# A top-k threshold search on VectorE with other operands for its comparison: low and step in place of a scaled trial value

**Profiler page.** How to read it: one execution, slowest core, us unless ns; L and a number is a source line. 1 busy time by engine, 2 the same in 40 slices (tenths; PEclk the granted TensorE clock), 3 DMA queues, 4 the chain that set the end, 5 groups by cost and what they waited for, 6 DMA issues and landing times.

```text
span 596.8 us, 24264 instructions
## 1 busy us (share of the span) xinstructions
PE 460.9 (77%) x9741; PEld 368.7 (62%) x9741; DVE 448.1 (75%) x2307; ACT 308.4 (52%) x1573; POOL 93.7 (16%) x200
## 2 busy tenths in 40 slices
PE   2000466644888999999999999999999999978762
PEld 2000355532667977887887787688678768866641
DVE  4999898987788768768867865875786697567543
ACT  4149866637346545644554563455455346434423
POOL 2050000003111003200600410140041014002002
PEclk9999998556655555555555555555555555555555
DMA  8304200000000000000000000000000000000000
GB/s 307 151 1 140 72 2 1 2 2 0 1 4 3 4 3 3 4 5 10 4 3 13 4 3 13 3 4 3 12 3 4 13 3 4 3 13 2 4 10 9
DMA packets 8329, 12.58 MB, mean 21 GB/s; under 512 B 764, under 2 KB 6936, under 8 KB 8216
## 3 DMA queue, kind: packets, MB, share of 16 engines
q1 hardware_dynamic: 8072, 10.50, 5.1%
q10 hardware_dynamic: 144, 0.52, 0.3%
HBM read 9.98 MB, written 1.05 MB: 18 GB/s over the span
## 4 chain that ended last, share of the span: by engine, by line
PE 66%; DVE 16%; ACT 11%; issue 4%; POOL 1%; DMA 1%; SPq 1%; ACTq 0%; DVEq 0%; POOLq 0%
PE pk L902 37%; PE psA L805 8%; PE psA L747 7%; PE psA L677 4%; DVE hpart L1310 3%; ACT w_d L484 2%; ACT wq L484 2%; PE psB L681 2%; ACT cnt_sb L493 2%; PE psB L784 2%; PE psB L862 1%; ACT rrow L612 1%; ACT zrow L614 1%; DVE pk L1305 1%; PE psB L773 1%
## 5 line engine op out<-in xcount | busy, mean ns | idle before, releaser
L902 PE MATMUL pk<-hpart,whi 128*128 128x4 f16 (+1 forms) x5120 | 226.9, 167 | 0.0
L902 PE MATMUL pk<-hpart,wlo 128*128 128x4 f16 x3072 | 187.0, 168 | 23.9 <-DVE hpart L1310 18.5
L902 PEld LDWEIGHTS pk<-hpart,wlo 128*128 128x128 f16 x3072 | 142.7, 105 | 92.3 <-DVE hpart L1310 89.3
L902 PEld LDWEIGHTS pk<-hpart,whi 128*128 128x128 f16 x5120 | 195.8, 103 | 0.0
L612 ACT ACTIVATE rrow<-pk 128x8 f32<-128x8 f32 x256 | 46.0, 180 | 139.0 <-PE pk L902 137.1
L1305 DVE TENSOR_TENSOR_SCAN pk<-rrow,pk 128x24 f32<-128x24 f32 x256 | 54.2, 212 | 70.4 <-ACT rrow L612 58.7
L614 ACT ACTIVATE zrow<-pk 128x8 f32<-128x8 f32 x256 | 46.2, 180 | 63.1 <-PE pk L902 63.1
L1310 DVE TENSOR_TENSOR_SCAN hpart<-zrow,pk 128x24 f16<-128x24 f32 x256 | 52.1, 204 | 31.6 <-ACT pk L616 31.0
L677 PE MATMUL psA<-onesb,hit 128*128 128x1 bf16 x512 | 30.5, 169 | 53.9 <-DVE hit L1052 53.8
L805 PE MATMUL psA<-x1buf,wih 128*128 128x128 f32 x192 | 65.2, 452 | 0.9 <-DVE pk L1211 0.8
L677 PEld LDWEIGHTS psA<-onesb,hit 128*128 128x128 bf16 x512 | 23.8, 107 | 59.0 <-issue 51.3
(11 more groups left out here) (225 smaller groups left out, 759.1 us busy)
## 6 DMA issues: line engine op xcount, KB each, us to landing
w_g<-in_L_ffn_w_gate_dram SPq DMA_DIRECT2D x2, 1024.0 KB, 5.6
w_u<-in_L_ffn_w_up_dram SPq DMA_DIRECT2D x2, 1024.0 KB, 6.8
w_d<-in_L_ffn_w_down_dram SPq DMA_DIRECT2D x2, 1024.0 KB, 7.5
xs<-in_x_dram SPq DMA_DIRECT2D x4, 256.0 KB, 5.8
out_dram<-res SPq DMA_DIRECT2D x32, 32.0 KB, 1.6
whh<-in_L_cond_W_hh_dram SPq DMA_DIRECT2D x1, 768.0 KB, 9.7
wih<-in_L_cond_W_ih_dram SPq DMA_DIRECT2D x1, 768.0 KB, 10.9
cond_bc<-in_cond_dram ACTq DMA_DIRECT2D x1, 512.0 KB, 5.0
```

The costliest lines, as they stand in the source:

```text
L902: mm = nc.tensor.matmul(o, lhsT, rhs, start=False, stop=(last is not None and k == KC - 1), skip_group_check=True)
```

**Starting point.**

| group in the trace | operands | count | mean ns of one |
|---|---|---|---|
| compare, L1052 | 128x512 bf16 from int16, a number and a [128,1] operand | 128 | 350 |
| decide, L1059 | 128x2, PSUM and SBUF in | 64 | 159 |
| rebase, L1066 | 128x2, two numbers | 60 | 159 |
| L1316, TENSOR_SCALAR in the GRU | 128x8 in PSUM, one number | 256 | 165 |
| L1258, TENSOR_TENSOR in the second feed-forward | 128x256, one input in PSUM | 32 | 410 |

**Task.**

```python
def _L0_cond_ref(emb_s, emb_t, attention_weights, k):
    adj = emb_s * emb_t
    att = jax.nn.softmax(attention_weights, axis=-1) * (1.0 / np.sqrt(n).astype(np.float32))
    adj = adj * att
    adj = adj.at[:, diag, diag].set(-jnp.inf)
    flat = adj.reshape(g, n * n)
    _, idx = jax.lax.top_k(flat, k)
    out = jnp.zeros((g, n * n), dtype=adj.dtype).at[rows, idx].set(1.0)
...
x = x + _L0_ffn_ref(_L0_cond_ref(fside_BxSx1_0, cond_2048[:, None, :], x, 2560), w_gate, w_up, w_down)
x = x + _L1_ffn_ref(_L1_cond_ref(cond_2048, x, W_ih, W_hh, b_ih, b_hh), ...)
```

**Change tried.** The trial value is now kept as two [128, 1] values per batch. `compare` subtracts `low` from the keys and tests against `sg`, where it multiplied the keys by a constant and tested against `try_at`; both of its scalars are now [128, 1] operands. `decide` takes a step from a table, `stepv`, as a [128, 1] operand and no longer adds `base`. `lower` (SCALAR_TENSOR_TENSOR with a [128, 1] operand from `nhalf`) stands where `rebase` (TENSOR_SCALAR with two numbers) stood, 64 of them for 60. GpSimd writes the two tables with 32 memsets of one column. The hunks that only rename buffers and semaphores and set their first values are left out.

```diff
@@ -344,6 +346,9 @@
             nc.gpsimd.memset(meanf[:, :], 1.0 / (I * H)).then_inc(const_ok, 1)
             for t, value in ((c_mean, 1.0 / I), (c_eps, 1e-6), (c_down, 2.0 ** -4), (c_up, 16.0)):
                 nc.gpsimd.memset(t[:, :], value).then_inc(const_ok, 1)
+            for n in range(16):
+                nc.gpsimd.memset(stepv[:, n:n + 1], 2.0 ** (15 - n)).then_inc(const_ok, 1)
+                nc.gpsimd.memset(nhalf[:, n:n + 1], -2.0 ** (14 - n)).then_inc(const_ok, 1)
             pool.wait_ge(const0, 3)
             nc.gpsimd.affine_select(out=ident[:, :], in_=ident[:, :], compare_op=ALU.not_equal, fill=1.0, base=0,
                                     pattern=[[-1, P]], channel_multiplier=1).then_inc(const0, 1)
@@ -701,7 +706,7 @@
                     for b in range(B):
                         mm = nc.tensor.transpose(pk[2 * j + c][:, b * P:(b + 1) * P], xs[:, b, j, c * P:(c + 1) * P], ident[:, :])
             mm.then_inc(xT_ps, 1)
-            pe.wait_ge(const_ok, 12)
+            pe.wait_ge(const_ok, 44)
             for s in range(2):
                 for n in range(32):
                     count(32 * s + n, n % 2, hit_ok, 64 * s + 2 * n)
@@ -976,8 +981,8 @@
                 dve.wait_ge(x_in[b], 16)
                 v.tensor_reduce(nrmax[:, b, :], xs[:, b, :, :], AX.X, ALU.max, negate=True).then_inc(nrmax_ok, 1)
             for s in range(2):
-                v.memset(base[s][:, :], -0.5).then_inc(base_ok, 1)
-                v.memset(try_at[s][:, :], 0.0).then_inc(try_ok, 1)
+                v.memset(low[s][:, :], 0.0).then_inc(low_init, 1)
+                v.memset(sg[s][:, :], 0.0).then_inc(sg_ok, 1)
 
             dve.wait_ge(cond_in, 16)
             dve.wait_ge(cols_ok, 1)
@@ -1002,7 +1007,7 @@
             for b in range(B):
                 dve.wait_ge(flip_ok, b + 1)
                 v.tensor_tensor(key[:, b, :], flat(adj[:, b, :, :]).bitcast(I32), flip[:, b, :], ALU.bitwise_xor).then_inc(key_ok, 1)
-            dve.wait_ge(const_ok, 12)
+            dve.wait_ge(const_ok, 44)
             for b in range(B):
                 dve.wait_ge(key_ok, b + 1)
                 halves = key[:, b, :].bitcast(I16)
@@ -1044,46 +1049,47 @@
 
             def search(s, keys):
 
-
                 def compare(p, b):
 
                     if b % 2 == 0:
-                        dve.wait_ge(try_ok, p * 2 + (32 * s + 1 + b // 2))
-                    v.tensor_scalar(hit[:, b, :], keys[:, b, :], 2.0 ** (p - 16), try_at[s][:, b:b + 1],
-                                    ALU.mult, ALU.is_ge).then_inc(hit_ok, 1)
+                        dve.wait_ge(sg_ok, p * 2 + (32 * s + 1 + b // 2))
+                    v.tensor_scalar(hit[:, b, :], keys[:, b, :], low[s][:, b:b + 1], sg[s][:, b:b + 1],
+                                    ALU.subtract, ALU.is_ge).then_inc(hit_ok, 1)
+
+                def lower(p, g):
+
+                    two = slice(2 * g, 2 * g + 2)
+                    dve.wait_ge(hit_ok, p * 4 + (64 * s + 2 * g + 2))
+                    v.scalar_tensor_tensor(low[s][:, two], low[s][:, two], nhalf[:, p:p + 1], sg[s][:, two],
+                                           ALU.add, ALU.add).then_inc(low_ok, 1)
 
                 def decide(p, g):
                     two = slice(2 * g, 2 * g + 2)
-                    dve.wait_ge(base_ok, 30 * s + 2 * p + (g + 1 if p else 2))
+                    wait(dve, low_ok, p * 2 + (32 * s + g + 1))
                     dve.wait_ge(total_ps, p * 2 + (32 * s + g + 1))
-                    v.scalar_tensor_tensor(try_at[s][:, two], psB_bank[g][:, 0:2], float(TOPK), base[s][:, two],
-                                           ALU.is_ge, ALU.add).then_inc(try_ok, 1)
-
-                def rebase(p, g):
-
-                    two = slice(2 * g, 2 * g + 2)
-                    dve.wait_ge(try_ok, p * 2 + (32 * s + g + 3))
-                    v.tensor_scalar(base[s][:, two], try_at[s][:, two], 2.0, -0.5, ALU.mult, ALU.add).then_inc(base_ok, 1)
+                    v.tensor_scalar(sg[s][:, two], psB_bank[g][:, 0:2], float(TOPK), stepv[:, p:p + 1],
+                                    ALU.is_ge, ALU.mult).then_inc(sg_ok, 1)
 
                 for b in range(B):
                     compare(0, b)
+                lower(0, 0)
                 decide(0, 0)
                 for p in range(1, 16):
-                    if p > 1:
-                        rebase(p - 2, 1)
+                    lower(p - 1, 1)
                     compare(p, 0)
                     compare(p, 1)
                     decide(p - 1, 1)
-                    rebase(p - 1, 0)
+                    lower(p, 0)
                     compare(p, 2)
                     compare(p, 3)
                     decide(p, 0)
-                rebase(14, 1)
+                lower(15, 1)
                 decide(15, 1)
 
-                dve.wait_ge(try_ok, 32 * s + 34)
-                v.tensor_scalar(thr[s][:, :], try_at[s][:, :], -0.5, None, ALU.add).then_inc(thr_ok, 1)
-
+                dve.wait_ge(sg_ok, 32 * s + 34)
+                v.scalar_tensor_tensor(thr[s][:, :], low[s][:, :], -0.5, sg[s][:, :], ALU.add, ALU.add).then_inc(thr_ok, 1)
+
+            dve.wait_ge(low_init, 2)
             dve.wait_ge(khi_ok, B)
             search(0, khi)
 
```

More of the change, by code:

```diff
@@ L83, in adaln_ffn_d2 @@
         offdiag = sb("offdiag", [P, NJ, H], I16)
+        stepv = sb("stepv", [P, 16], F32)
+        nhalf = sb("nhalf", [P, 16], F32)
         nrmax = sb("nrmax", [P, B, NJ], F32)
@@ L98, in adaln_ffn_d2 @@
         cnt_sb = sb("cnt_sb", [P, B], F16)
-        try_at = [sb(f"try_at{s}", [P, B], F32) for s in range(2)]
-        base = [sb(f"base{s}", [P, B], F32) for s in range(2)]
+        low = [sb(f"low{s}", [P, B], F32) for s in range(2)]
+        sg = [sb(f"sg{s}", [P, B], F32) for s in range(2)]
         thr = [sb(f"thr{s}", [P, B], F32) for s in range(2)]
@@ L203, in adaln_ffn_d2 @@
         hit_ok, part_ps, part_sb, total_ps = (sem(n) for n in ("hit_ok", "part_ps", "part_sb", "total_ps"))
-        base_ok, try_ok, thr_ok = (sem(n) for n in ("base_ok", "try_ok", "thr_ok"))
+        low_init, low_ok, sg_ok, thr_ok = (sem(n) for n in ("low_init", "low_ok", "sg_ok", "thr_ok"))
         xT_ps, xT_ok = sem("xT_ps"), sem("xT_ok")
```

**Outcome.** Change in run time: +0.99%.

The changed kernel takes 605.28 us (median of 4 runs, 604.56 to 606.2), the kernel before 599.5 us (4 runs, 598.53 to 600.04). The ratio is 1.0099 with a 95% interval of 1.0079 to 1.0119: the change costs 5.8 us. The profiled execution took 605.58 us, with a span of 603.9 us against 596.8 us. The span of before belongs to its fastest run, which is why the spans stand 7.1 us apart and the medians 5.8 us.

The account below looks back on a forecast made before the run. VectorE was taken to set the pace: 0.115 us more for each of 64 half passes, 7.4 us; dependences alone gave 4.8 to 7.0 us. The prediction took 6.5 us, giving 605.6 us, range 602.0 to 609.0 us.

Parts of the forecast that it names:

- One more operand costs about 57 ns: In compare, decide and lower: each added [128,1] operand costs about 57 ns; compare 405 ns, decide about 200, lower about 215.
- A second operand costs as much as the first: In the compares: two [128,1] operands seem to cost twice one, 110 ns for the two, so 405 ns replaces 350.
- The prediction's rival: In the searches: second operand loads with the first, small operations hide, time about 599.5 us; chance of within 0.3%: 0.11.
- The costs by the loop of dependences, 4.8 to 7.0 us: In both searches: a pass gains 0.11 us in compares, 0.04 to 0.11 in decide and lower, over 32 passes.
- VectorE itself sets the pace, 0.96 us per half pass: In both searches: VectorE's work rises from 0.74 to 0.96 us, above the present 0.845; 64 half passes cost 7.4 us.
- The 32 memsets cost little: On GpSimd, long before the tables are read: the 32 memsets cost little; no size given.
- Everything behind the searches moves with them: After the two searches: everything shifts along with their end; no separate size given.

**Why the prediction was right, and which of its steps missed.**

The main cause is measured. In a pass of a search VectorE runs three kinds of operation: compare (512 keys against the trial value), decide (the total of hits against 2560) and a small third one (rebase before, lower after). The changed kernel gives each of the three one more [128,1] operand (one value per partition, read from memory, and not a number held by the instruction), and each such operand adds 55 to 60 ns to the instruction's record. All three lie in a closed loop of dependences that runs 16 times in each of two searches. With a number in place of each of these operands (0.0 for `low`, which leaves the subtraction out of the comparison), and everything else of the change kept, the kernel took 600.22 us, against 605.28 us with the operands and about 599.5 us before.

- **One more operand costs about 57 ns: right.** The prediction's estimate came from a comparison and a clamp of the same size, 481 and 424 ns. Compare was to take 405 ns and took 406; lower was to take 215 ns and took 210 (155 with a number); decide was to take 200 ns and took 217 (158 with a number). Decide's estimate was 17 ns short because it assumed that dropping the second tensor would bring it to 142 ns; it brought it from 159 to 158.
- **A second operand costs as much as the first: right.** The prediction's rival was that both are loaded together and the compares stay at 350 ns. The kernel before with only a second operand added to its compares, and 16 memsets for its table, had them at 410 ns and took 603.34 us, 3.9 us over the kernel before.
- **The costs by the loop of dependences, 4.8 to 7.0 us: right.** A pass is the distance from decide to the compares, the two compares, and 0.87 us for TensorE, ScalarE and the way back. Before that is 0.20 + 0.62 + 0.87 = 1.69 us, after 0.27 + 0.73 + 0.87 = 1.87 us. 32 passes x 0.18 us = 5.8 us, and the medians differ by 5.8 us. That the two agree so well is in part luck: the interval of the ratio is 4.7 to 7.1 us, and it holds some 0.8 us that the operands don't explain (see what stays open). With the operands left only in the compares the loss was 3.7 us, left only in decide and lower 2.4 us; both of these hold the 0.8 us too. Without it they are 2.9 and 1.7 us, 4.6 us together, where the changed kernel has 5.1 us over the one with numbers everywhere.
- **VectorE itself sets the pace, 0.96 us per half pass: wrong.** A half pass is one group's turn on VectorE; the four batches go in two groups. It takes 1.87 / 2 = 0.935 us, and VectorE's own work in it is 0.91 us. The step that failed counted the 0.12 us between rebase and the compares as time that rebase takes, and added lower's 0.055 us to it. Most of that distance is the compare waiting for decide to end. With numbers in decide and lower, the compares started 0.20 us after decide whether lower between them started 0.08 us or 0.12 us after it (both occur in turn); now that decide's record is 0.22 us they start 0.27 us after it. In both cases that is 0.04 to 0.05 us behind decide's end, so decide's operand alone would account for the 0.07 us, and lower's may cost the loop nothing; the two were only changed together. What decides is the run with the operands only in decide and lower: VectorE had 0.79 us of work per half pass, less than the 0.845 us that a half pass lasted before, and the kernel was still 2.4 us slower. With the operands only in the compares, VectorE's pace allowed 0.3 us of loss and 3.7 us were measured. The two bounds lie near each other in the changed kernel (1.82 and 1.87 us per pass), so the wrong one gave 7.4 us where the right one gives 5.8 us. The prediction took 6.5 us, between the two, and its own reasoning, that VectorE sets the pace, would have given 7.4 us. So the closeness of 605.6 us to the measured 605.28 us is partly luck: the change itself cost 5.8 us where 6.5 us were forecast, and 0.4 of these 0.7 us were made up by the kernel before, which stood at 599.12 us in the forecast and at 599.5 us in the comparison.
- **The 32 memsets cost little: right as far as seen.** In the changed kernel's profile the first compare starts at 63.95 us, 0.67 us later than before (63.28 us), but x arrived 0.81 us later too (VectorE's first work is at 7.06 us for 6.25 us). In three other kernels with the same 32 memsets the first compare started 56.8 to 57.3 us after VectorE's first work, where the kernel before has 57.0 us and the changed one 56.9 us.
- **Everything behind the searches moves with them: right.** From the start of the second threshold's computation to the end there are 596.8 - 125.69 = 471.1 us before and 603.9 - 132.99 = 470.9 us after.

The Trainium skill, in "VectorE: DVE Perf Modes", section "The TRN2 errata — SBUF-src ops pay a fixed extra latency per instruction", holds that VectorE operations with their source in SBUF are slower by a fixed cost per instruction, not by a factor. The traces agree that most of a small operation is such a fixed cost: rebase takes 159 ns for two columns, where a compare takes 350 ns for 512. They don't tie it to SBUF, for decide with its counts in PSUM takes 158 to 159 ns as well. The [128,1] operand comes out of the traces as a fixed cost too, 56 ns at 512 columns (350 to 406) and 55 to 59 ns at two (155 to 210, 158 to 217).

**What stays open.** The kernel with numbers in place of all three operands was 0.8 us (interval 0.2 to 1.3 us) over the kernel before. In its profile, as in all four profiles with the changed order and waits, each search has one place where VectorE pauses though nothing it waits for is late; neither the kernel before nor the one with only its compares altered shows such a place. In the profile of the changed kernel:

```profile
85.62 0.21 DVE L1063 SCALAR_TENSOR_TENSOR low<-low,nhalf,sg 128x2 f32<-128x2 f32 x1
...
85.92 0.74 DVE L1056 TENSOR_SCALAR hit<-khi,low,sg 128x512 bf16<-128x512 int16 x2
...
114.06 0.22 DVE L1070 TENSOR_SCALAR sg<-psB,stepv 128x2 f32<-128x2 f32 x1 [0.26 <-issue]
```

The compare that otherwise starts 0.13 us after lower starts 0.30 us after it, and VectorE is idle for 0.26 us before a decide. Such a pause lengthens its pass by 0.17 to 0.35 us. In the profile with numbers everywhere the pauses add 0.24 and 0.34 us, and the two searches together, from the first compare to the second threshold, take 62.93 us for 62.41 us, so they would account for 0.5 of the 0.8 us. What makes them was not tried. In the profile of the changed kernel the same stretch takes 69.04 us, 6.6 us more than before: 5.8 us by the passes, 0.5 us by the pauses, and 0.3 us that were not traced further.

**What to carry to other kernels.**

In a loop of short dependent operations, look at the kind of each scalar and not only at the count of instructions: a value known when the program is written belongs in the instruction as a number, since as a [128,1] operand it cost 55 to 60 ns each time here, more than a third of a two-column operation of 155 to 159 ns. To find the pace of two interleaved groups, sum the latencies of one group's loop and the engine's start-to-start distances separately, and don't take a distance that contains a wait for a result as work of the engine; the larger of the two sums should be the pace. In the six kernels here it was the loop's sum each time, so the case where the engine's is larger was not seen.

**What the runs showed that was not expected.**

- TensorE's granted clock had no visible effect on the length of a pass. The first search ran at 1.00 in the kernel before and at 0.50 in the changed one, and in both decide follows the last matmul's start by 0.29 to 0.30 us. Within the kernel before a pass took 1.69 us at full clock and 1.69 us in the second search, whose mean was 0.52, and with numbers in place of the new operands it took 1.68 us at 0.50.
- Comparison with a threshold from PSUM costs the same with and without a second tensor of two columns: 159 ns as SCALAR_TENSOR_TENSOR with `base`, 158 ns as TENSOR_SCALAR with two numbers.
